# Down products by tile with early preparation of the cross attention, and query slots turned by fp32r matmuls

## The diff under test

The down products run tile after tile, with one PSUM bank each, and the low-rank factor is multiplied from the other side (`dA` stationary, 512 tokens moving, 22 products). The turns of the key slots stand between halves of tiles, the last half tile stands behind the first query turn. Residual, norm and query slots are formed by tile: the first two tiles ahead of the first turn, tile 2 and the residual of tile 3 ahead of the maxima, the norm of tile 3 and the slots of the second sequence within the steps j. The query slots are fp32r, written without a copy in between, and turned by a matmul with the identity. The row maxima go to a buffer `top` of their own. The scale of the scores moves from the query norm to the keys. At the start of feed0 the input is split into high and low parts by tile, and its low-rank products become fp32r ones with both parts.

```diff
                 transposes(2, xn, xn_ok, 1)
 
-                pe.wait_ge(*xnT_ok(2, NT))
-                pe.wait_ge(*ff_in(0, 16 * 8))
+                pe.wait_ge(*xhl_ok(0, NT))
+                pe.wait_ge(*al_ok(0, 1))
                 for m, n in enumerate(("gA", "uA")):
                     for c in range(DC):
-                        mm = pe.matmul(ps[0:3 * R0, 5 + 2 * m, :], v(n)[:, c, :], xnT[:, c, :], start=(c == 0),
-                                       stop=(c == DC - 1))
+                        for p, part in enumerate(("xh", "xl")):
+                            mm = pe.matmul(ps[:, 5 + 2 * m, :], v(n)[:, c, :], v(part)[:, c, :],
+                                           start=(c == 0 and p == 0), stop=(c == DC - 1 and p == 1))
                 mm.then_inc(la_ok.sem, 1)
-                pe.wait_ge(*xhl_ok(0, 1))
                 for f in range(F0):
                     w = F0W[f]
...
-                pe.wait_ge(*hp_ok(0, F0))
+                pe.wait_ge(*lc_ok(0, F0 - 1))
                 for f in range(F0):
                     w = F0W[f]
                     pe.wait_ge(*hl_ok(0, f + 1))
-                    pe.wait_ge(*di_ok(0, f + 1))
-                    for t in range(NT):
-                        for p, part in enumerate(("hh", "hl")):
-                            lhsT = v(part)[0:w, f, t * P:(t + 1) * P]
-                            end = f == F0 - 1 and p == 1
-                            pe.matmul(ps[:, t, :], lhsT, v("di")[0:w, f, :], start=(f == 0 and p == 0), stop=end)
-                            mm = pe.matmul(ps[:, 4, t * P:t * P + 2 * R0], lhsT, v("dA")[0:w, f, :],
-                                           start=(f == 0 and p == 0 and t == 0), stop=end,
-                                           skip_group_check=True)
-                mm.then_inc(d_ok.sem, 1)
-                pe.wait_ge(*ud3_ok(0, 1))
-                for t in range(NT):
-                    mm = pe.transpose(ps[0:3 * R0, 5, t * P:(t + 1) * P],
-                                      v("ud3")[:, t, :, :].rearrange("p c r -> p (c r)"), ident)
-                mm.then_inc(udt_ok.sem, 1)
+                    for p, part in enumerate(("hh", "hl")):
+                        mm = pe.matmul(ps[0:3 * R0, 5, :], v("dA")[0:w, f, :],
+                                       v(part)[0:w, f, :], start=(f == 0 and p == 0), stop=(f == F0 - 1 and p == 1))
+                mm.then_inc(ud_ok.sem, 1)
+                pe.wait_ge(*di_ok(0, F0))
+                down(0, 0, F0)
                 pe.wait_ge(*uds_ok(0, 1))
                 for t in range(NT):
-                    mm = pe.matmul(ps[:, 4 + t, :], v("udh")[:, t * P:(t + 1) * P], v("dB")[:, :],
-                                   start=True, stop=True)
+                    pe.matmul(ps[:, LBANK[t], :], v("udh")[:, t * P:(t + 1) * P], v("dB")[:, :], start=True, stop=False)
+                    mm = pe.matmul(ps[:, LBANK[t], :], v("udh")[0:R0, t * P:(t + 1) * P], v("dBlo")[:, :], start=False,
+                                   stop=True)
                 mm.then_inc(dlo_ok.sem, 1)
-
-            def context():
-
-                pe.wait_ge(*kst_ok(0, 2))
-                pe.wait_ge(*x_ok(1, 1))
-                for i in range(XG):
-                    g, b = i // 2, i % 2
+                half = F0 // 2
+                down(1, 0, half)
+                pe.wait_ge(*xl_ok(0, 2))
+                context(0)
+                down(1, half, F0)
+                context(1)
+                down(2, 0, half)
+                context(2)
+                down(2, half, F0)
+                context(3)
+                down(3, 0, half)
+
+            def down(t, f0, f1):
+                for f in range(f0, f1):
+                    w = F0W[f]
+                    for p, part in enumerate(("hh", "hl")):
+                        mm = pe.matmul(ps[:, FBANK[t], :], v(part)[0:w, f, t * P:(t + 1) * P], v("di")[0:w, f, :],
+                                       start=(f == 0 and p == 0), stop=(f == F0 - 1 and p == 1))
+                if f1 == F0:
+                    mm.then_inc(d_ok.sem, 1)
+
+            def context(n):
+
+                if n == 0:
+                    pe.wait_ge(*kst_ok(0, 1))
+                    pe.wait_ge(*kh_ok(0, 1))
+                for i in range(2 * n, 2 * n + 2):
+                    b, g = i // (XG // 2), i % (XG // 2)
                     if i >= 2:
                         pe.wait_ge(*kx_ok(0, i - 1))
                     for kt in range(KT):
...
-                        mm = pe.transpose(ps[:, 4 + i % 2, kt * P:(kt + 1) * P], src, ident)
+                        mm = pe.transpose(ps[:, 4 + 2 * (i % 2), kt * P:(kt + 1) * P], src, ident)
                     mm.then_inc(kt_ok.sem, 1)
...
                 def turn(u, done):
                     b = u // (NU // B)
+                    if u % (NU // B) == 0 and done is qt_ok:
+                        pe.wait_ge(*qp_ok(k, b + 1))
+                        pe.wait_ge(*ql_ok(k, b + 1))
+                        pe.wait_ge(*qd_ok(k, b + 1))
                     for p in range(2):
                         pr = 2 * (u % (NU // B)) + p
                         for qt in range(QT):
                             src = qst[:, b * QT + qt, 2 * pr:2 * pr + 2, :].rearrange("p h s -> p (h s)")
-                            mm = pe.transpose(ps[:, 7, p * S + qt * P:p * S + (qt + 1) * P], src, ident)
+                            mm = pe.matmul(ps[:, 7, p * S + qt * P:p * S + (qt + 1) * P], src, identr[:, :],
+                                           start=True, stop=True)
                     mm.then_inc(done.sem, 1)
 
...
-                pe.wait_ge(*qst_ok(k, 3))
+                if k == 0:
+                    pe.wait_ge(*xl_ok(0, NT))
                 turn(0, qt_ok)
+                if k == 0:
+                    down(3, F0 // 2, F0)
...
                     scores(m)
+                pe.wait_ge(*fin_ok(k, NT))
+                if k == 0:
+                    pe.wait_ge(*vx_ok(0, 1))
                 for j in range(NJ + 2):
                     u, s = j // KT, j % KT
                     if j < NJ:
...
             def feed0():
-                turned(2)
+                for t in range(NT):
+                    act.wait_ge(*tr_ok(2, t + 1))
+                    act_copy(v("xh")[:, :, t * P:(t + 1) * P],
+                             ps[:, 4 + t, :].rearrange("p (c q) -> p c q", c=DC)).then_inc(xnT_ok.sem, 1)
+                    if t == 1:
+                        act.wait_ge(*fa_in(0, 16 * 2))
+                        for n in ("gA", "uA"):
+                            ins = act_copy(v(n)[:, :, 0:3 * R0], v(n + "raw")[:, :, :])
+                        ins.then_inc(ah_hi.sem, 1)
                 act.wait_ge(*ff_in(0, 16 * 8))
 
...
+
+                def doubled(b):
+                    act.wait_ge(*qh_ok(k, b + 1))
+                    for h in range(2):
+                        slots = query_slots(b, h)
+                        ins = act_copy(slots[:, :, :, XD:2 * XD], slots[:, :, :, 0:XD])
+                    ins.then_inc(qd_ok.sem, 1)
+
...
+
+                def finished(t):
+
+                    if k == 0:
+                        dve.wait_ge(*d_ok(0, t + 1))
+                        step(dve.tensor_tensor(v("dsum")[:, :], ps[:, FBANK[t], :], v("dsc")[:, :], ALU.mult))
+                        dve.tensor_tensor(x[:, t, :], x[:, t, :], v("dsum")[:, :], ALU.add).then_inc(fin_ok.sem, 1)
+                    else:
+                        dve.wait_ge(*base_ok(1, t + 1))
+                        dve.tensor_tensor(x[:, t, :], x[:, t, :], ps[:, t, :], ALU.add).then_inc(fin_ok.sem, 1)
+                    dve.wait_ge(*fin_ok(k, t + 1))
+
+                def measured(t):
+                    step(dve.bn_stats(stats[:, t, :], x[:, t, :]))
+                    dve.bn_aggr(mv[:, t, :], stats[:, t, :]).then_inc(mv_ok.sem, 1)
+
+                def normalised(t):
+                    dve.wait_ge(*rstd_ok(n, t + 1))
+                    dve.tensor_scalar(xn[:, t, :], x[:, t, :], mv[:, t, 0:1], rstd[:, t:t + 1],
+                                      ALU.subtract, ALU.mult).then_inc(xn_ok.sem, 1)
+
+                def high(b, h):
+                    if h == 0:
+                        dve.wait_ge(*xn_ok(n, 2 * b + 2))
+                    ins = dve.tensor_copy(query_slots(b, h)[:, :, :, 0:XD], query_heads(b, h))
+                    if h:
+                        ins.then_inc(qh_ok.sem, 1)
+
+                def low(b, h):
+                    if h == 0:
+                        dve.wait_ge(*qh_ok(k, b + 1))
+                    slots = query_slots(b, h)
+                    ins = dve.tensor_tensor(slots[:, :, :, 2 * XD:3 * XD], query_heads(b, h),
+                                            slots[:, :, :, 0:XD].bitcast(F32), ALU.subtract)
+                    if h:
+                        ins.then_inc(ql_ok.sem, 1)
...
+                if k:
+                    dve.wait_ge(*xb_ok(1, 1))
+                finished(0)
```

(174 more changed lines are left out.)

69 lines of the change are left out of this document (32 added, 37 removed).

## The computation

```python
def _qlinear(x, q, scale, A, Bm):
    w = (q - 7.5) * (scale * 0.005)[:, None]
    return einsum('bsh,oh->bso', x, w) + 0.02 * (x @ A @ Bm)      # A, Bm: rank 32
g, u = _qlinear(x, gate...), _qlinear(x, up...)                   # 512 -> 1376
ffn = _qlinear(silu(g) * u, down...)                              # 1376 -> 512

# cross attention: 32 heads of 16, keys and values are the context (512 rows)
scores = einsum('bsgrd,btgd->bgrst', xq, xk) / sqrt(16) + mask
out = einsum('bgrst,btgd->bsgrd', softmax(scores), xv)

x = x + L0_xattn(layernorm(x))
x = x + L0_ffn(layernorm(x))       # feed0
x = x + L1_xattn(layernorm(x))     # cross(0)
x = x + L1_ffn(layernorm(x))       # mixture(0)
x = x + L2_xattn(layernorm(x))
x = x + L2_ffn(layernorm(x))       # mixture(1)
x = x + L3_xattn(layernorm(x))     # cross(1)
x = x + L3_ffn(layernorm(x))
```

## The kernel as it stood

| | |
|---|---|
| median of 3 runs | 916.43 us (913.18 to 916.89) |
| the profiled execution, its own time | 911.33 us |
| its span, mean granted TensorE clock | 909.2 us, 0.85 |
| PE busy | 726.7 us (80%) |
| DVE busy | 532.1 us (59%) |
| ACT busy | 429.7 us (47%) |
| POOL busy | 232.2 us (26%) |

### Profiler output for the unedited kernel

The page is one execution under the profiler, slowest core; times in us unless marked ns, Lnnn a source line. Parts: engine busy times, 40 slices in busy tenths (PEclk is TensorE's granted clock), DMA queues, the critical chain, the costliest instruction groups (busy, mean ns, idle before and its releaser), DMA issues.

```text
span 909.2 us, 13603 instructions
## 1 busy us (share of the span) xinstructions
PE 726.7 (80%) x5220; PEld 462.2 (51%) x5220; DVE 532.1 (59%) x1235; ACT 429.7 (47%) x594; POOL 232.2 (26%) x355
## 2 busy tenths in 40 slices
PE   4888590998955999997978858465799999469888
PEld 3664460586842444443657536242344444149777
DVE  5665849654075666663577274765566666454671
ACT  3684542465023666665123763510376666423431
POOL 6023313333041000101530521332000100326631
PEclk9856596799966999999987867768599999769989
DMA  9901001100021000000020000002200000024301
GB/s 222 376 3 30 0 1 33 30 1 1 1 77 43 1 2 2 1 3 1 1 82 1 1 0 1 0 0 80 82 2 2 1 2 2 1 81 133 111 1 46
DMA packets 19207, 33.15 MB, mean 36 GB/s; under 512 B 3092, under 2 KB 12712, under 8 KB 18888
## 3 DMA queue, kind: packets, MB, share of 16 engines
q1 hardware_dynamic: 19144, 32.30, 11.1%
HBM read 31.24 MB, written 1.05 MB: 36 GB/s over the span
## 4 chain that ended last, share of the span: by engine, by line
PE 67%; DVE 19%; ACT 6%; POOL 4%; issue 3%; DVEq 0%; POOLq 0%; ACTq 0%
PE ps L856 8%; PE ps L844 8%; PE ps L881 6%; PE ps L996 5%; PE ps L833 5%; PE ps L769 5%; PE ps L867 4%; PE ps L787 3%; PE ps L951 3%; PE ps L1018 3%; DVE xn L1395 2%; PE ps L689 2%; PE ps L707 2%; DVE stats L1404 2%; PE ps L578 1%
## 5 line engine op out<-in xcount | busy, mean ns | idle before, releaser
L1702 DVE CUSTOM_DVE_ANT_0 junk<-ps,mask_q 128x512 bf16<-128x512 f32 x256 | 166.5, 688 | 88.3 <-PE ps L844 88.3
L1295 ACT ACTIVATE px<-ps 128x1024 f32<-128x1024 f32 x128 | 131.0, 1024 | 50.0 <-PE ps L867 46.3
L474 PE MATMUL ps<-identr,xn 128*128 128x128 f32 x128 | 30.9, 389 | 92.6 <-DVE xn L1395 48.8
L844 PE MATMUL ps<-kx,qt 50*128 50x512 f32 x256 | 80.0, 528 | 4.4 <-DVE qst L1702 3.0
L856 PE MATMUL ps<-mask,ident 128*32 128x512 bf16 x1024 | 80.3, 391 | 0.0
L881 PE MATMUL ps<-px,vx 128*32 128x256 f32 x1024 | 77.5, 379 | 1.1 <-ACT px L1295 1.1
L474 PEld LDWEIGHTS ps<-identr,xn 128*128 128x128 f32 x128 | 20.9, 197 | 102.1 <-DVE xn L1395 53.1
L1945 POOL CAST mh<-qst 128x8 fp32r<-128x8 f32 x32 | 6.1, 192 | 243.6 <-DVE qst L1702 243.6
L1982 POOL TENSOR_TENSOR wlo<-wraw,whi 128x1792 fp32r<-128x1792 f32 (+2 forms) x13 | 50.8, 3931 | 58.7 <-ACT whi L1060 58.7
L833 PE MATMUL ps<-identr,qst 128*128 128x128 f32 x256 | 45.5, 304 | 23.6 <-ACT qst L1060 20.7
L867 PE MATMUL ps<-qm,kx 50*128 50x512 f32 x256 | 60.0, 408 | 0.0
(11 more groups left out here) (288 smaller groups left out, 1600.4 us busy)
## 6 DMA issues: line engine op xcount, KB each, us to landing
wraw<-in_wg SPq DMA_DIRECT2D x4, 896.0 KB, 5.9
wraw<-in_wu SPq DMA_DIRECT2D x4, 896.0 KB, 6.1
mw<-in_mw SPq DMA_DIRECT2D x2, 1552.0 KB, 6.4
wraw<-in_wd SPq DMA_DIRECT2D x4, 768.0 KB, 4.5
gq<-in_gq SPq DMA_DIRECT2D x4, 688.0 KB, 15.5
uq<-in_uq SPq DMA_DIRECT2D x4, 688.0 KB, 18.4
dq<-in_dq SPq DMA_DIRECT2D x3, 768.0 KB, 21.5
mst<-in_maskT SPq DMA_DIRECT2D x4, 512.0 KB, 10.9
```

What stands on the lines that cost most here:

```text
L474: mm = pe.transpose(ps[:, 4 + t, c * P:(c + 1) * P], src[:, t, c * P:(c + 1) * P], ident)
L844: pe.matmul(ps[:, 4 + h, :], v("qt%d" % (u % 2))[rows(h), p * S + qt * P:p * S + (qt + 1) * P], kx[rows(h), gp, b * S2:(b + 1) * S2], star ...
L1295: act.activation(v("px%d" % (j % 4))[:, :, :], ps[:, bank:bank + 2, :], ACT.Exp)\
L1702: dve.tensor_tensor_reduce(v("junk")[:, h, :], ps[:, 4 + h, :], v("mask_q")[:, qt, :], 1.0, -3.0e38, ALU.add, ALU.max, qst[:, b * QT + qt, ...
```

## A guess before measuring

TensorE was taken as the limit only while it has work, with 40 us of serial steps between down products and steady cross attention. 916.4 - 27 - 7 - 3 = 879 us, range 864 to 898.

## Timing with the edit

The edit saved 3.4% of the run time.

The changed kernel took 882.92 us (median; 880.14 to 886.06, 4 runs) against 914.8 us before (911.79 to 916.89, 4 runs) in the same comparison: ratio 0.9655, 95% interval 0.9603 to 0.9707. The profiled execution has a span of 878.9 us against 909.2 us, 30.3 us less.

The account below looks back on a forecast made before the run.

Parts of the forecast that it names:

- 27 us for all this: Down products to steady cross attention: fewer narrow products and low rank, key turns, half the norm beside tiles; 27 us gained.
- The second cross attention: Between last product and first turn, two tiles instead of four must be prepared: about 7 us gained net.
- The turns: Query-slot turns as fp32r products, 0.135 us each instead of 0.147 us for a transposition: 3 us gained over 256 turns.
- The rival price: Short fp32r turns cost by columns, 0.248 us at 128, adding 26 us; time ends near 938 us; chance of slower 0.04.
- The earlier split gains and costs about equally: Start of the feed-forward: splitting its input earlier gains and costs about equally, so nothing was counted in the sum.

## Looking back

### Why the prediction held, and where its terms missed

The time fell by 31.9 us, from 914.8 to 882.9 us (ratio 0.9655, interval 0.9603 to 0.9707); the forecast was 879 us from 916.4 us, 37 us less, with a range of 864 to 898.

**Main cause.** Before the change TensorE was busy for only 9.8 of the 27 us between the down products and the cross attention, while low rank, residual, norm and query slots ran on the other engines. Now they run beside the down tiles. From the copy of the last gate chunk, which ends the gate products of the feed-forward, to the first mask, with which the steady steps of the cross attention begin, it is 47.6 us instead of 75.1 us: 27.5 of the 30.3 us by which the profiled span fell. With the chain put behind the down products again, and nearly all else as after the change, this stretch took 62.4 us and the kernel 898.0 us: the overlap alone makes 14.8 us. Another 8.7 us lie between the last gate chunk and the end of the down products: about 4.2 us because 88 narrow products with `dA` became 22 of 512 columns, about 1.8 us because the old products began at a lower clock (0.59 over four us), and 2.7 us because TensorE stands idle less while the last chunk is gated. The last 3.9 us are a shorter chain behind the products.

The prediction had 27 us for all this, with the first mask at 267 us; it came at 269.0 us, as the feed-forward ended 2.3 us later. That the 27 us were met so closely is partly luck: from the last gate chunk to the first query turn it forecast some 36 us (219 to 255 us) and 32.2 us were measured, and from that turn to the first mask it forecast 12 us and 15.4 us were measured, against 13.6 us before. Half a down tile (2.8 us) and the residual of the last tile now stand in there.

**The second cross attention.** The forecast was 7 us, because two tiles instead of four have to be ready. The stretch from the first residual tile to the first mask fell from 29.6 to 21.7 us, 7.8 us. The size was right, the reason only partly: with all four tiles prepared first it took 26.6 us, so that 4.8 us are the split. The other 3.0 us stay without it; the passes over the queries that are gone are the likely reason, not tested by themselves.

**The turns: a term that came to nothing.** A turn brings a 128x128 block of query slots into columns. The prediction counted 3 us over 256 turns, at 0.135 us for an fp32r product instead of 0.147 us for a transposition, taken from a product of 64 columns. Four turns take 0.59 us after the change as before, and with transpositions put back nothing moved (133.4 us from the first mask to the last output turn, against 133.5). The rival price, 0.248 us a turn by the columns, is refuted by the same row. The Trainium skill, page "TensorE: Matmul & The Clock Gate", section "LDWEIGHTS (loading the stationary operand)", has the time of a load go by its columns and not by its rows. The trace agrees on the rule for the low-rank and down products (0.18 us with 32 rows and 0.19 us with 96 and 128, all of 128 columns, and 0.16 us with 96 columns). It doesn't settle the turns: with 128 columns in both, the load records are 0.19 us in the fp32r form and 0.14 us in the transposition, and the turns follow each other every 0.147 us all the same. What sets that spacing stays open.

**"The earlier split gains and costs about equally": wrong by 3 us.** The split of the feed-forward's input into high and low parts by tile was put at nothing. From the first variance of the feed-forward block to its last gate chunk it took 66.6 us, 2.9 us more than before. The prediction gave the loads no price: one wait covers eight loads, and seven of them now stand behind the end of the first block, where four did before. The last one, the down scale, landed 8.0 us after its issue, at 166.5 us, and only then did ScalarE convert the factors that the first chunk needs. Of the 2.9 us, 1.2 us are the later start of the first low-rank product of the gate (22.5 us behind the variance, 21.4 us before); most of the rest is the lower clock that the gate products then found, 0.84 behind an idle stretch of 4.0 us. With a semaphore of their own for these factors, and the copies of `dA` behind them, the stretch was 62.9 us and the kernel took 876.65 us in one run. The Trainium skill, page "DMA: Bandwidth & Descriptors", section "Issuing engines are not separate DMA queues", says that transfers run on the same 16 engines and interleave there, whichever engine started them. The doubled landing time of the down scale, 8.0 us behind the other loads against 4.0 us where it was issued before, fits that; no run tests it alone.

**A cost that the prediction lacked.** Each cross attention takes 133.5 us from its first mask to its last output turn, 1.9 us more than before. In the first 8 us of it the granted clock is 0.50, against 0.76 before, which is an estimate of 8 x 0.26 = 2.1 us of lost work. Over the kernels before and after and five variants of the changed one the stretch follows this clock (131.6 to 131.7 us at 0.76, 132.6 to 132.9 us at 0.62 and 0.58, 133.4 to 133.6 us at 0.50), with or without the vector work that the change put into these steps. Why the clock rises later is open: extra products that kept TensorE busy ahead of it did not raise it.

The sum by stretches: -27.5 - 7.8 + 2.9 + 1.9 + 1.9 = -28.6 us; the rest of the 30.3 us lies in the three other stretches (-0.5, -0.9, -0.2 us; all terms are rounded).

### What to carry to other kernels

Where one engine waits for a chain of small steps on the others, cut its last big job into tiles and let the chain run on the first tile while the later ones are multiplied; the gain is bounded by the length of that chain, and its size can be estimated ahead from the windows. A product whose output has few columns can cost more than its columns say (with 512 columns a product took 0.23 us here, and one of 64 columns beside it brought the pair to 0.34 us), so try to multiply it from the other side if that makes the moving operand wide. A wait that covers many loads ends with the last of them: give the loads that are needed first a semaphore of their own (here that, with a new order of the copies behind them, shortened the stretch by 3.6 us in one run). And compare by stretches: a change may gain in one and lose in the next, where the clock starts lower.

### What the hardware showed that was not expected

A busy record of TensorE was no sign of a full clock here. With the extra mask products (32 output columns each) between the scores (50 rows) it was busy for 19.8 us without a gap and was granted 1.2 GHz throughout. The clock also fell while it was busy, in the middle of the down tiles, behind eight low-rank products of 96 and 32 rows. Windows of the changed kernel, before, in and behind the fall:

```profile
226.90:232.40 5.50, 5.46 (x24) 4.51 (x25) 1.43 (x2) 3.97 (x5) 5.38 (x5) 1.00 0.00 0
232.40:235.90 3.50, 3.50 (x11) 1.42 (x9) 0.00 (x0) 0.00 (x0) 0.65 (x1) 1.00 0.00 0
235.90:239.90 4.00, 4.00 (x11) 3.10 (x12) 3.87 (x7) 0.00 (x0) 0.00 (x0) 0.57 0.00 0
239.90:243.60 3.70, 3.70 (x23) 3.13 (x22) 1.42 (x3) 1.08 (x2) 0.81 (x2) 1.00 0.00 0
```

The stretch of the low-rank products (232.4 to 235.9 us) still has the full clock; the ten down products behind it took 4.08 us instead of 2.32 us:

```profile
234.17 0.43 PE ps L801
234.60 0.43 PE ps L802
...
235.46 0.43 PE ps L802
235.89 4.08 PE ps L821 x10
...
244.49 2.32 PE ps L821 x10
```

The Trainium skill, page "TensorE: Matmul & The Clock Gate", Part 1, has activity release the throttle. The 19.8 us of gapless busy records at 0.50, and the fall to 0.57 among busy records, do not show such a release, so the granted clock has to be read beside the busy time.

All but the first of the eight low-rank products took 0.43 us each at the full clock, where other products of 512 columns take 0.23 us. The weight loads of the trace (PEld) show the difference. Between down products each load starts with the product before its own and runs under it; on either side of a product with 32 rows it starts only with its own product:

```profile
231.81 0.19 PEld L821 LDWEIGHTS ps<-di,hh 96*128 96x128 f32 x1
232.03 0.40 PE L821 MATMUL ps<-di,hh 96*128 96x512 f32 x1
...
233.24 0.19 PEld L801 LDWEIGHTS ps<-dB,udh 96*128 96x128 f32 x1 [0.24 <-issue]
233.25 0.50 PE L801 MATMUL ps<-dB,udh 96*128 96x512 f32 x1
233.67 0.18 PEld L802 LDWEIGHTS ps<-dBlo,udh 32*128 32x128 f32 x1 [0.24 <-issue]
233.67 0.50 PE L802 MATMUL ps<-dBlo,udh 32*128 32x512 f32 x1
```

0.19 us of load and 0.23 us of product are an estimate of 0.42 us. That the change between 32 and 96 rows is what keeps the load back was not tested.
